# The last iteration of a pipelined attention layer, reordered around the next chunk's normalization

## What was changed

In both layers the last iteration (i = NW - 1) is taken out of the loop and written out. On VectorE the root steps and the offset of chunk one, which stood behind the whole iteration, stand ahead of the key rotation of window six, and `rotate_q(seven)` stands right behind `norms(seven)`. On ScalarE the four pairs of normalizing operations are spread over the iteration; before, they stood behind it in one block. In every iteration `rotate_q(mid)` is the first operation of VectorE, and two of the reciprocals trade places with a neighbour. Some other neighbours are swapped further on.

```diff
@@ TensorE: the last iteration written out, in the order that it had @@
+                    turn_x(seven)
+                    scores(five, 0)
...
+                    turn_p(five, 3)
@@ ScalarE @@
                         p_out(att, 0)
                         exponentials(att, 3)
+                    if new is not None:
+                        square(new, 0)
+                    if att is not None:
                         p_out(att, 1)
                     if new is not None:
-                        square(new, 0)
                         square(new, 1)
...
-                    for i in range(HEAD, NW):
+                    for i in range(HEAD, NW - 1):
                         iteration(layer, i)
...
-                    normalize(one)
+                    x_out(seven)
+                    o_out(four)
+                    exponentials(five, 0)
+                    exponentials(five, 1)
+                    v_out(seven)
+                    exponentials(five, 2)
+                    p_out(five, 0)
+                    exponentials(five, 3)
+                    normalize(one, 0, (0,))
+                    p_out(five, 1)
+                    normalize(one, 0, (1,))
+                    square(seven, 0)
+                    square(seven, 1)
+                    normalize(one, 0, (2,))
+                    p_out(five, 2)
+                    normalize(one, 0, (3,))
+                    q_out(six)
+                    k_out(six)
+                    p_out(five, 3)
+                    if layer > 0: split_ffn(layer, (4,))
+                    if layer > 0: split_ffn(layer, (5,))
                     o_out(five)
                     exponentials(six, 0)
...
+                    p_out(six, 1)
                     exponentials(six, 3)
-                    p_out(six, 1)
...
+                        u_high(two, 0)
                         square(seven + 1, 0)
-                        u_high(two, 0)
@@ GpSimd: the last iteration written out, and one swap @@
+                        bias(two)
                         u_low(two, 0)
-                        bias(two)
@@ VectorE, every iteration @@
                 def iteration(layer, i):
                     new, mid, att, end = (tile(layer, i - stage) for stage in range(4))
+                    if mid is not None:
+                        rotate_q(mid)
                     if att is not None:
                         masks(att, 0)
...
                         inverse(att, 0)
                     if mid is not None:
-                        rotate_q(mid)
-                    if att is not None:
-                        inverse(att, 1)
-                    if mid is not None:
                         scale_k(mid)
                     if att is not None:
                         masks(att, 2)
+                        inverse(att, 1)
                         masks(att, 3)
...
+                    if att is not None:
+                        inverse(att, 3)
                     if mid is not None:
                         rotate_sum(mid)
-                    if att is not None:
-                        inverse(att, 3)
@@ VectorE, the last iteration and behind it @@
-                    for i in range(HEAD, NW):
+                    for i in range(HEAD, NW - 1):
                         iteration(layer, i)
                         if i == NW - 2:
                             norm(one, 0, (0,), range(CT - 1))
-                        if i == NW - 1:
-                            norm(one, 0, (0,), (CT - 1,))
-                            norm(one, 0, range(1, LN_INCS))
-                            offset(one, 0)
+                    rotate_q(six)
+                    masks(five, 0)
+                    split_x(seven)
+                    masks(five, 1)
+                    split_o(four)
+                    inverse(five, 0)
+                    inverse(five, 1)
+                    scale_k(six)
+                    masks(five, 2)
+                    masks(five, 3)
+                    norm(one, 0, (0,), (CT - 1,))
+                    norm(one, 0, range(1, 4))
+                    norm(one, 0, range(4, 8))
+                    norm(one, 0, range(8, LN_INCS))
+                    offset(one, 0)
+                    rotate_k(six, 0)
+                    inverse(five, 2)
+                    rotate_k(six, 1)
+                    add(four)
+                    rotate_sum(six)
+                    inverse(five, 3)
+                    norms(seven)
+                    rotate_q(seven)
                     masks(six, 0)
                     masks(six, 1)
                     split_o(five)
-                    rotate_q(seven)
                     inverse(six, 0)
+                    inverse(six, 1)
                     scale_k(seven)
-                    inverse(six, 1)
                     h_full(one, 1)
-                    h_full(one, 0)
                     masks(six, 2)
                     masks(six, 3)
+                    h_full(one, 0)
                     split_h(one, 1)
                     split_h(one, 0)
+                    add(five)
                     inverse(six, 2)
                     rotate_k(seven, 0)
-                    add(five)
                     rotate_k(seven, 1)
```

More of the change, by code:

```diff
@@ L1681, in _ @@
                     one, two = layer * NC, layer * NC + 1
-                    five, six, seven = (layer * NW + NW - back for back in (3, 2, 1))
-                    for i in range(HEAD, NW):
+                    four, five, six, seven = (layer * NW + NW - back for back in (4, 3, 2, 1))
+                    for i in range(HEAD, NW - 1):
                         iteration(layer, i)
+                    turn_x(seven)
+                    scores(five, 0)
+                    values(four, 1)
+                    project(seven, 2)
+                    scores(five, 1)
+                    project_out(four)
+                    turn_p(five, 0)
+                    project(seven, 0)
+                    turn_p(five, 1)
+                    project(seven, 1)
+                    turn_p(five, 2)
+                    values(five, 0)
+                    turn_qk(six, 0, seven)
+                    turn_qk(six, 1, seven)
+                    turn_p(five, 3)
                     scores(six, 0)
@@ L2101, in _ @@
                     one, two = layer * NC, layer * NC + 1
-                    six, seven = (layer * NW + NW - back for back in (2, 1))
-                    for i in range(HEAD, NW):
+                    five, six, seven = (layer * NW + NW - back for back in (3, 2, 1))
+                    for i in range(HEAD, NW - 1):
                         iteration(layer, i)
@@ L2113, in _ @@
                                 lw.ffn_low(pool, layer, piece)
+                    weigh(five, 0)
+                    weigh(five, 1)
+                    weigh(five, 2)
+                    weigh(five, 3)
+                    newton(seven)
+                    if layer > 0: lw.ffn_low(pool, layer, 4)
+                    if layer > 0: lw.ffn_low(pool, layer, 5)
                     weigh(six, 0)
@@ L2435, in _ @@
                     split_o(seven)
+                    mix(one, 3)
                     add(seven)
-                    mix(one, 3)
                     mix(one, 4)
@@ L2446, in _ @@
                         finish(one)
+                        split_x(seven + 1)
                         mix(two, 0)
-                        split_x(seven + 1)
                         norms(seven + 1)
@@ L2455, in _ @@
                         rotate_k(seven + 1, 1)
+                        mix(two, 2)
                         rotate_sum(seven + 1)
-                        mix(two, 2)
                         norms(seven + 2)
@@ L2463, in _ @@
                     else:
+                        mix(one, 5)
                         norms_of(two, 1)
-                        mix(one, 5)
                         h_full(two, 1)
```

## The program it belongs to

```python
h = layernorm(x) * (1 + ca) + sa
x = x + ga * full_attention(h)
h = layernorm(x) * (1 + cb) + sb
y = h
for l in range(2):                              # the two layers that the change touches
    t = shift_token(y)                          # second half of the columns from the row before
    q, k, v = split(t @ wqkv[l])                # 8 heads of 64
    q, k = rotary_xpos(l2norm(q) * qs[l], l2norm(k) * ks[l])
    y = y + local_attention(q, k, v) @ wo[l]    # windows of 128 rows: own window and the one before
    t = layernorm(shift_token(y)) * lg[l] + lb[l]
    a, g = split(t @ w1[l] + b1[l])
    y = y + (a * gelu(g)) @ w2[l] + b2[l]
x = x + gb * y
```

## Where the time went without the edit

| what | value |
|---|---|
| median of 3 runs (lowest, highest) | 639.36 us (636.01, 639.55) |
| profiled execution, own time | 641.06 us |
| its span, slowest core (core 1) | 639.3 us |
| spans of the eight cores | 632.5 to 639.3 us |
| busy: TensorE, VectorE, ScalarE, GpSimd | 554.0, 449.0, 376.3, 244.0 us |

### Profiler output for the unedited kernel

How to read it: one execution, slowest core, us unless ns; L and a number is a source line. 1 busy time by engine, 2 the same in 40 slices (tenths; PEclk the granted TensorE clock), 3 DMA queues, 4 the chain that set the end, 5 groups by cost and what they waited for, 6 DMA issues and landing times. The chain is left out here.

```text
span 639.3 us, 11254 instructions; the slowest of 8 cores (632.5 to 639.3 us)
## 1 busy us (share of the span) xinstructions
PE 554.0 (87%) x3934; PEld 356.2 (56%) x3934; DVE 449.0 (70%) x1125; ACT 376.3 (59%) x845; POOL 244.0 (38%) x355
## 2 busy tenths in 40 slices
PE   2796699999999999679999777888989999688987
PEld 2452233333333334547777566777867777466867
DVE  4457979999999922878779865255378889764442
ACT  1240068888888886247787745633377677755531
POOL 1006300620003000045777432655455677533645
PEclk9697579999999999999999978899999999897989
DMA  8084873262020042100004003000050000200010
GB/s 200 27 243 109 113 96 134 40 80 67 3 61 25 1 141 51 46 9 3 8 6 135 8 5 79 2 3 1 2 144 6 5 6 6 71 5 5 5 34 33
DMA packets 31756, 32.21 MB, mean 50 GB/s; under 512 B 11962, under 2 KB 26323, under 8 KB 31700
## 3 DMA queue, kind: packets, MB, share of 16 engines
q1 hardware_dynamic: 30850, 30.45, 19.5%
q10 hardware_dynamic: 850, 1.05, 0.9%
HBM read 22.97 MB, written 7.34 MB: 47 GB/s over the span
## 5 line engine op out<-in xcount | busy, mean ns | idle before, releaser
L1022 ACT ACTIVATE fa_P<-bank 128x512 f32<-128x512 f32 x256 | 139.4, 598 | 61.8 <-PE bank L897 56.4
L1049 DVE TENSOR_REDUCE fa_mx<-bank 128x2 f32<-128x1024 f32 x128 | 154.3, 1224 | 11.2 <-PE bank L867 9.7
L2033 POOL TENSOR_TENSOR la_pn<-la_pr,la_ri 128x512 f32<-128x512 f32 (+1 forms) x64 | 70.0, 1101 | 75.5 <-DVE la_ri L2179 74.1
L914 PE MATMUL bank<-fa_P,fa_V 128*32 128x256 f32 x1024 | 83.0, 397 | 2.8 <-ACT fa_OT L1008 2.2
L1522 PE MATMUL bank<-lw_wqkv,ft_xT 128*128 128x512 f32 x270 | 74.1, 410 | 6.2 <-DVE ft_xT L2206 2.2
L1824 ACT ACTIVATE la_pr<-la_sm,la_mn 128x256 f32<-128x256 f32 (+1 forms) x128 | 62.1, 488 | 26.3 <-DVE la_mn L2170 17.0
L1621 PE MATMUL bank<-la_hT,lw_w 128*128 128x512 f32 x264 | 72.5, 425 | 4.3 <-DVE la_uF L2272 2.2
L2170 DVE CUSTOM_DVE_ANT_0 la_sm<-bank,lw_mask,la_rn 128x256 f32<-128x256 f32 (+1 forms) x128 | 53.2, 463 | 32.0 <-issue 32.0
L1621 PEld LDWEIGHTS bank<-la_hT,lw_w 128*128 128x128 f32 x264 | 51.8, 204 | 18.5 <-DVE la_uF L2272 3.6
L1522 PEld LDWEIGHTS bank<-lw_wqkv,ft_xT 128*128 128x128 f32 x270 | 47.4, 188 | 19.4 <-ACT ft_xT L1787 4.1
L1834 ACT COPY la_pT<-bank 128x512 f32<-128x512 f32 (+1 forms) x64 | 35.6, 556 | 28.3 <-PE bank L1568 18.2
(11 more groups left out here) (226 smaller groups left out, 980.4 us busy)
## 6 DMA issues: line engine op xcount, KB each, us to landing
parts_d<-pj_parts SPq DMA_DIRECT2D x8, 512.0 KB, 6.3
lw_stage<-in_L_ffn_wqkv SPq DMA_DIRECT2D x2, 1536.0 KB, 8.6
lw_stage<-in_L_ffn_w SPq DMA_DIRECT2D x4, 640.0 KB
lw_trig<-in_trig SPq DMA_DIRECT2D x2, 1024.0 KB, 6.8
fa_K<-parts_d SPq DMA_DIRECT2D x12, 128.0 KB, 4.3
fa_Q<-parts_d SPq DMA_DIRECT2D x12, 128.0 KB, 7.1
lw_stage<-in_L_ffn_w SPq DMA_DIRECT2D x2, 682.0 KB
pj_x<-in_L_attn_x SPq DMA_DIRECT2D x2, 512.0 KB, 9.8
```

The source lines that it names most:

```text
L914: last = nc.tensor.matmul(pO[h * 32:(h + 1) * 32, cols], V[:, s, kb, h, :], Pr[:, t % 2, h, cols], start=(kb == 0 and part == 0), stop=(kb ...
L1022: nc.scalar.activation(Pr[:, t % 2, h, :], pS[:, i % T, :], ACT.Exp).then_inc(exped.sem, 1)
L1049: nc.vector.tensor_reduce(mx[:, half, :, a, q, kh], row_slot(("row", j)), AX.X, ALU.max).then_inc(row_free, 1)
L2033: nc.gpsimd.tensor_tensor(pn[:, hp % 2, :, lo:], pr[:, hp % 2, :, lo:], inv, ALU.mult).then_inc(s["weighted"].sem, 1)
```

## Forecast, written ahead of the run

It took TensorE to bound the iterations before the last and its idle hand-off to hold the gain: 2 us wait plus about 1 clock less 0.5, 2.5 per layer, 5 for two, so 634.3 us, range 629.5 to 640.5.

## Measured

Run time went down by 1.5%.

The changed kernel takes 629.7 us (median of 4 runs, 627.29 to 631.72) against 639.45 us (median of 4, 636.01 to 641.14) before: ratio 0.9851, 95% interval 0.9818 to 0.9883, about 9.5 us. Its profiled execution took 627.29 us, the fastest of its four, and its cores span 618.0 to 625.5 us (632.5 to 639.3 before), so two profiled executions set side by side overstate the gain.

The account below looks back on a forecast made before the run.

Parts of the forecast that it names:

- the middle iterations have no slack: Pipelined iterations before the last: TensorE busy about 13.3 of every 14 us, so q's moved rotation wins next to nothing.
- The remaining swaps I put at zero: Neighbour swaps outside the hand-off and q's rotation: forecast to bring zero.
- the hole ahead of the first mask: Middle iterations: VectorE's 2.42 us wait before a window's first mask, into which q's rotation (0.73 + 0.68 us) fits.
- The hand-off's term, 5 us: After the last iteration: 2 us of wait and about 1 of clock, less 0.5, per layer; 5 us for two.
- The statement that most is repaid: Hand-off: of at most 8.4 us per layer most is lost again, window six's scores coming about 2.7 us later.
- that stretched iteration: Each layer's last iteration, lengthened by the work moved into it: 0.5 us per layer taken off the gain.
- The way to the slower side: Last iteration: offset wait stalls TensorE about 3 us per layer, windows six and seven return 1 us; 643 us.

## Afterwards

### Why the prediction was right in direction and short in size

It forecast 634.3 us, faster by 5 us; the kernel took 629.7 us, faster by about 9.5. The direction was right, though the larger chance (0.56) was put on a change within 1%. The time lies inside the range from 629.5 to 640.5 by 0.2 us, and that is luck: the sum was made of the wrong terms, one too large and two put at nothing.

**The main cause is not the reordered last iteration.** Of the 9.5 us the six small swaps in the feed-forward part further on bring the most: with them alone the kernel before went from about 640 to 634.7 us (ratio 0.9908, interval 0.9884 to 0.9932), and the changed kernel without them took 636.9 us (ratio 0.9939), so they are worth 5.6 to 5.9 us. The largest piece seen is one of them: with one VectorE mix put back behind the statistics of the next chunk's last window, the stretch behind chunk two's turned rows in layer two grew from 31.6 to 34.1 us. The new order in the middle iterations is worth 2.8 to 3.6 us (left out of the changed kernel: 632.7 us; alone: 636.3 us, ratio 0.9943). The hand-off, meaning the last iteration with the normalization spread over it and q's rotation behind the norms, is worth 1.3 to 2.6 us (left out: 631.8 us, ratio 0.9871; alone: 637.9 us, 0.9960). The parts do not simply add: alone they come to 12.1 us, left out to 9.7. By the mean span of the eight cores over all runs, instead of the slowest core (634.4 us before, 623.1 changed), they are worth 5.9, 4.8 and 3.3 us left out and 4.5, 3.1 and 2.5 alone, in the same order.

**"The remaining swaps I put at zero"** is the step that failed most; they brought 5.6 to 5.9 us. (Turned rows are a chunk's normed rows once TensorE has transposed them; a mix is VectorE's product that makes a block of u; p are the attention's weights.) In layer two the last mix of chunk one had stood behind 3.4 us of statistics and root steps. That made GpSimd's gating step late, and it fell onto VectorE's split of the normed rows: the two operations of the split took 3.46 us beside it and 2.30 us with the swaps, and TensorE's wait for them shrank from 2.01 to 0.82 us. The stretch from chunk two's turned rows to the end took 32.7 to 34.3 us before and 31.5 to 31.7 us on every core of all five kernels profiled with this swap. Of these 2.3 us on the mean, 1.2 are the wait. The rest is the clock, which fell behind the wait of 2.0 us on six of the eight cores (34.2 us, against 32.7 on the two others) and on none behind 0.8 us. In layer one the split of x ahead of a mix cut a wait of TensorE from 1.91 to 1.57 us, after which the clock no longer fell: 15.2 us on all cores, where three had taken 17.1. With the layer-two mix alone put back the wait was 2.0 us again, the clock fell on seven cores and the last stretch grew by 2.5 us, while the time (631.25 us, ratio 0.9861) doesn't tell it from the whole change. The split of x was measured only with all six swaps together, and the other four were not tried apart.

**That the middle iterations have no slack** (13.3 us busy of 14) was wrong by 2.8 to 3.6 us. The 0.7 us left over in each held a real wait of about 0.5. In one iteration the chain was followed: q's rotation stood ahead of the third mask, ScalarE's exponentials waited 1.84 us for that mask, and a copy behind them in ScalarE's list held TensorE up for 0.50 us; the new order took 0.7 us off. In the three behind it the wait was for GpSimd's weights, shrank from about 0.5 to 0.2 to 0.4 us, and they gained 0.1 to 0.3 us each. The rotation did go for free into the hole ahead of the first mask, as predicted; that this would shorten a chain behind it was missed. A busy share near 95% was read as a bound, where the waits of the other 5% had to be followed.

**The hand-off's term, 5 us**, was two to four times too large. The mechanism was as described: the wait of 5.70 us vanished, the turned rows came 2.2 us (layer one) and 3.0 us (layer two) earlier with the hand-off changed alone, and 1.3 and 2.6 us earlier in the changed kernel, where 2 was forecast. The exponentials of window six came at about the same time, and its scores in layer two 2.7 us later, as forecast. The statement that most is repaid held in layer one almost to the full: a wait of 2.62 us for p's third weights, whose reciprocal now stands behind the root steps, came up inside the last iteration, and the work behind it ran at the low clock (the products with v 1.98 us instead of 1.09), so that the scores came 4.7 us later. With the hand-off changed alone the stretch behind grew by 1.9 us. The forecast had put that stretched iteration at 0.5 us. It is the clock that tells the cores apart: in that kernel the wait was the same on all cores, but the four whose clock fell behind it took 73.8 us from the last turn of x to chunk two's turned rows, and the four others 69.8 to 71.5, where the median core took 72.5 before. In layer two the gain stayed: the wait was shorter (1.88 us on core 2), and the clock fell on four of the eight cores in that stretch of the changed kernel, against seven in layer one. Whether the shorter wait is the reason was not tried.

**The way to the slower side** was a stall of TensorE by about 3 us per layer in the last iteration, through ScalarE's wait for the offset ahead of the second copy of p. A stall of nearly that size came, 2.62 us in layer one and 1.88 us in layer two, but on another path: ScalarE's wait was 1.50 and 0.88 us, and what TensorE waited for were p's third weights. The kernel did not get slower by it, as it saved the wait of 5.70 us.

### What to carry to other kernels

Cost every swap in a diff, the small ones first: ask of each operation that moves which late operation stood behind it on its own in-order engine, and who waits for that one. An engine at 95% in the critical stretch can still wait 0.5 us in a round on a chain that begins with the order of another engine. And idle time that is moved rather than removed can cost the clock in its new place, so look at the granted clock of the stretch it moves to.

### What the runs showed of the hardware

The split of h (VectorE, two operations with both inputs in SBUF, the on-chip memory) took 1.29 us alone in the first layer. Before, with a GpSimd operation of 2.70 us beside it, it took 3.46 us: 0.69 for the first operation, and 2.85 for the second, which ended at 606.11, some 0.55 us after GpSimd's end at 605.56. With the swaps it took 2.30 us: the first operation, which met GpSimd's, took 1.70 and ended 0.54 us after it, and the second, alone, 0.68. That looks like waiting for the whole of the other's operation and not like sharing. The Trainium skill, SBUF — State Buffer, section "Who interferes with whom", says that a VectorE instruction with two SBUF inputs contends with a GpSimd instruction that reads SBUF, and calls contention for the ports that the two share an exclusive lock. By that rule, the trace agrees: all eight cores show the same durations within 0.03 us.

The price goes the other way too: the two last weighting operations of GpSimd beside VectorE's key rotation and sum took 3.45 us together in a middle iteration of the changed kernel, where two undisturbed ones take 2.04, and the mean of all went from 1101 to 1260 ns. In that iteration TensorE did not wait for them.

Clock falls followed waits of TensorE of 1.91 us (three of eight cores), 2.0 us (24 of 40 cores in the five kernels without the layer-two mix's swap) and 2.6 us (seven of eight cores in the changed kernel, four of eight with the hand-off alone). After 1.57 us in the place of the 1.91, and 0.82 us in the place of the 2.0, the clock stayed at 1.00 there on every core of the kernel with the swaps alone. In the first of these places the swaps were thus worth 0.3 us on most cores and 1.9 us on three, in the second 1.2 and 2.7.
